# Eight cores, long convolution and ternary FFN: other places for the layer-norm pieces, the weight scaling and the first tile's passes

**Profile.** The page is one execution under the profiler, slowest core; times in us unless marked ns, Lnnn a source line. Parts: engine busy times, 40 slices in busy tenths (PEclk is TensorE's granted clock), DMA queues, the critical chain, the costliest instruction groups (busy, mean ns, idle before and its releaser), DMA issues.

```text
span 936.6 us, 13091 instructions; the slowest of 8 cores (924.3 to 936.6 us)
## 1 busy us (share of the span) xinstructions
PE 855.0 (91%) x4468; PEld 407.3 (43%) x4504; DVE 693.6 (74%) x922; ACT 641.6 (68%) x988; POOL 262.4 (28%) x212
## 2 busy tenths in 40 slices
PE   4779899999998988886599999999999999999996
PEld 1333344444444433333244444444444444444443
DVE  2666899888997768975568777777878777777863
ACT  4525878888886757639757666866677666866673
POOL 6030012243666666615311111211111211211110
PEclk9899999999999989988799999999999999999999
DMA  9993879978877666745201000000001010100001
GB/s 192 217 202 52 248 225 283 280 232 255 257 228 190 211 201 220 232 172 170 81 1 35 13 34 23 35 35 12 34 25 35 12 35 23 35 35 12 23 23 46
DMA packets 36881, 109.38 MB, mean 117 GB/s; under 512 B 4928, under 2 KB 7120, under 8 KB 36432
## 3 DMA queue, kind: packets, MB, share of 16 engines
q1 hardware_dynamic: 31104, 99.83, 34.6%
q0 software_dynamic: 4848, 8.67, 5.9%
q10 hardware_dynamic: 864, 0.04, 0.1%
HBM read 102.51 MB, written 14.69 MB: 125 GB/s over the span
## 4 chain that ended last, share of the span: by engine, by line
PE 45%; ACT 20%; issue 11%; DVE 9%; DMA 9%; POOL 4%; SPq 0%; ACTq 0%; POOLq 0%; DVEq 0%
PE ps L576 14%; PE ps L554 12%; PE ps L430 7%; ACT sqj L1108 4%; ACT xq2T L1048 3%; DMA stg<-w_t 3%; PE ps L529 3%; PE ps L437 3%; PE ps L518 2%; DMA Wg<-W_in 2%; DMA sc_w<-kept 2%; PE ps L497 2%; PE ps L496 2%; ACT r1s L1103 2%; ACT xpsq L1080 1%
## 5 line engine op out<-in xcount | busy, mean ns | idle before, releaser
L554 PE MATMUL ps<-wq,xq1T 128*128 128x512 fp8e4 x1024 | 232.2, 383 | 0.0
L1275 POOL TENSOR_SCALAR t2f<-r1s,asab 128x1024 f32<-128x1024 f32 x64 | 79.4, 1241 | 376.8 <-ACT r1s L1103 376.8
L554 PEld LDWEIGHTS ps<-wq,xq1T 128*128 128x128 bf16 x1024 | 100.2, 99 | 118.8 <-issue 4.1
L850 DVE TENSOR_TENSOR t2f<-t2f,nw2r 128x1024 f32<-128x1024 f32 x64 | 79.8, 1247 | 91.5 <-ACT sqj L1108 91.5
L430 PE MATMUL ps<-Wg,xnT 128*128 128x512 bf16 x601 | 140.1, 383 | 2.7 <-ACT xnT L1010 1.5
L1097 ACT ACTIVATE r1s<-ps,ch 128x1024 f32<-128x1024 f32 x64 | 71.2, 1113 | 88.2 <-PE ps L554 88.2
L576 PE MATMUL ps<-wq2a,xq2T 128*128 128x512 fp8e4 x512 | 115.7, 379 | 0.6 <-ACT xq2T L1048 0.6
L576 PE MATMUL ps<-wq2b,xq2T 128*128 128x512 fp8e4 x512 | 113.1, 380 | 0.0
L430 PEld LDWEIGHTS ps<-Wg,xnT 128*128 128x128 bf16 x624 | 60.8, 99 | 74.3 <-issue 5.5
L852 DVE TENSOR_REDUCE am<-t2f 128x1 f32<-128x1024 f32 x64 | 78.1, 1220 | 2.2
L576 PEld LDWEIGHTS ps<-wq2b,xq2T 128*128 128x128 bf16 x512 | 49.5, 98 | 56.9
(11 more groups left out here) (137 smaller groups left out, 1314.0 us busy)
## 6 DMA issues: line engine op xcount, KB each, us to landing
stg<-w_t SPq DMA_DIRECT2D x128, 512.0 KB, 6.7
out<-outb SPq DMA_DIRECT2D x16, 512.0 KB, 2.6
xr<-x_own SPq DMA_DIRECT2D x15, 512.0 KB, 9.3
Wg<-W_in POOLq DMA_DIRECT2D x24, 256.0 KB, 28.1
sc_xp<-xpo SPq DMA_DIRECT2D x16, 256.0 KB, 8.3
xp<-sc_xp SPq DMA_DIRECT2D x16, 256.0 KB, 2.7
Wo<-W_out POOLq DMA_DIRECT2D x8, 256.0 KB, 26.6
sc_w<-kept SPq DMA_DIRECT2D x16, 128.0 KB, 3.6
```

What stands on the lines that cost most here:

```text
L554: mm = e.matmul(half(i, h), xq1T[t % 2][:, dc * 128:(dc + 1) * 128], wq1[:, o:o + 512], start=(dc == 0), stop=(dc == 7))
L850: e.tensor_tensor(t2f[c][:], t2f[c][:], nw2r[:, c * 1024:(c + 1) * 1024], OP.mult)._wait_ge(sq2_set, u + 1).then_inc(t2_set, 1)
L1275: e.tensor_scalar(t2f[c][:], r1s[c % 2][:], asab[:, 0:1], asab[:, 1:2], OP.mult, OP.add)._wait_ge(relu2_set, u + 1).then_inc(h_set, 1)
```

**Old kernel.**

- time, median of 3: 940.25 us (940.0 to 940.35)
- profiled execution: 938.19 us, span of its slowest core 936.6 us (all cores 924.3 to 936.6)
- busy over the span: PE 855.0 us (91%), DVE 693.6 (74%), ACT 641.6 (68%), POOL 262.4 (28%)
- chain that ended last: PE 45%, ACT 20%, issue 11%, DVE 9%, DMA 9%, POOL 4%
- largest PE group: up projection, 128x512 fp8e4, 1024 matmuls, 232.2 us busy
- `stg` loads: 128 of 512 KB, 6.7 us from issue to landing (median)
- `xr` loads: 15 of 512 KB, 9.3 us
- `sc_xp` stores: 16 of 256 KB, 8.3 us

**Task.**

```python
def attn(x):                                   # x: (4, 4096, 1024)
    xn = layernorm(x) * gamma + beta
    v, x1, x2 = split(xn @ W_in + b_in, 3)     # W_in: (1024, 3072)
    y = v
    for k, gate in ((k0, x1), (k1, x2)):       # 128-tap causal filter per channel
        y = causal_conv(y, k) * gate
    return x + y @ W_out + b_out

def bitlinear(x, nw, w):                       # ternary weights, 8-bit activations
    h = rmsnorm(x) * nw
    s = 127 / max(abs(h));  hq = clip(round(h * s), -128, 127) / s
    m = mean(abs(w));       wq = clip(round(w / m), -1, 1) * m
    return hq @ wq.T

def ffn(x):
    h = bitlinear(x, norm1_w, w1)              # 1024 -> 4096
    h = act_scale * relu(h) ** 2 + act_bias
    return bitlinear(h, norm2_w, w2)           # 4096 -> 1024

x = layernorm(x + attn(x))
x = layernorm(x + ffn(x))
```

**Change tried.** On ScalarE, steps 3 to 17 take `ln1` after two pieces, `copy_re2` after five, `ln2` after six, where before `ln2` stood ahead of the pieces, `copy_re2` after four and `ln1` right behind it. GpSimd applies the first norm between the halves of its pieces and the second at the end of the step. Behind step 17, `relu`, `square` and `power` of tile 0 come ahead of the statistics of tiles 16 and 17, with `affine` and the stores set to match. In the head `filters(1)` goes behind `row_beta`, the scaling of the v weights and the tables go ahead of `normalise(2)`, and the third part of `W_in` is scaled by GpSimd instead of ScalarE. SyncE's program within the steps is as before.

```diff
@@ -302,7 +302,7 @@
     def has_v(i):
         return LEAD - 1 <= i and i + 1 < NALL
 
-    ring = [("filt", 0), ("filt", 1), ("t1", 0), ("filt", 2), ("filt", 3), ("t1", 1), ("row", 0),
+    ring = [("filt", 0), ("filt", 1), ("t1", 0), ("t1", 1), ("row", 0), ("filt", 2), ("filt", 3),
             ("v", 0), ("t1", 2), ("v", 1), ("t1", 3), ("row", 3), ("v", 2), ("t1", 4), ("v", 3),
             ("t1", 5), ("v", 4), ("t1", 6), ("v", 5), ("t1", 7), ("v", 6), ("row", 1), ("v", 7)]
     for i in range(1, NALL):
@@ -581,12 +581,12 @@
 
         filters(0)
         turn_xn(0)
-        filters(1)
         turn_xn(1)
         row_beta(0)
+        filters(1)
         proj_v(0)
+        row_bias(0)
         turn_xn(2)
-        row_bias(0)
         proj_v(1)
         turn_xn(3)
         row_bias(3)
@@ -896,15 +896,15 @@
         take_xnT(0)
         normalise(1)
         beta_cols()
+        take_xnT(1)
+        scale_wv()
+        tables()
+        normalise(2)
         filters(1)
-        take_xnT(1)
-        normalise(2)
-        scale_wv()
+        row(0)
         take_xnT(2)
         normalise(3)
-        row(0)
         eval_v(0)
-        tables()
         take_xnT(3)
         row(3)
         eval_v(1)
@@ -1010,12 +1010,12 @@
             e.activation(xnT_b(j)[:], psT[slot["t1", j]][:, 0:D], ACT.Identity)._wait_ge(
                 xn_turn, j + 1).then_inc(xnT_set, 1)
 
-        def scale_w(g):
+        def scale_w1():
 
             for c in range(8):
-                w = Wg[g][:, c * D:(c + 1) * D]
+                w = Wg[1][:, c * D:(c + 1) * D]
                 e.activation(w, w, ACT.Identity, scale=gamma_s[:, c:c + 1])._wait_ge(
-                    beta_mm, 8 * g + c + 1).then_inc(wg_set[g], 1)
+                    beta_mm, c + 9).then_inc(wg_set[1], 1)
 
         def copy_re1(j):
             if 2 <= j < 4:
@@ -1141,26 +1141,27 @@
         e.wait_ge(cc_set, 3)
         for j in range(LEAD):
             ln1(j)
-        scale_w(1)
+        scale_w1()
         copy_re1(1)
         copy_re1(2)
-        scale_w(2)
         for i in range(3, NALL):
             first, end = jobs_of(i)
+            a, b, c = (min(first + m, end) for m in (2, 5, 6))
             copy_re1(i)
-            if i >= 5:
-                ln2(i - 3)
+            work(first, a)
+            if LEAD <= i + 2 < NALL:
+                ln1(i + 2)
             if i == 17:
                 quant1(0)
-            mid = (first + end) // 2
-            work(first, mid)
+            work(a, b)
             copy_re2(i - 1)
             if i == 17:
                 for n in range(3):
                     w2_sign(n)
-            if LEAD <= i + 2 < NALL:
-                ln1(i + 2)
-            work(mid, end)
+            work(b, c)
+            if i >= 5:
+                ln2(i - 3)
+            work(c, end)
             if LEAD <= i + 2 < NALL:
                 take_xnT(i + 2)
         copy_re2(17)
@@ -1168,32 +1169,31 @@
         ln2(15)
         for n in range(3, 6):
             w2_sign(n)
-        ln2(16)
-        quant1(1)
-        w2_sign(6)
-        w2_sign(7)
         relu(0, 0)
         square(0, 0)
-        w2_sign(8)
+        w2_sign(6)
+        quant1(1)
         power(0, 0)
+        w2_sign(7)
         relu(0, 1)
         square(0, 1)
+        w2_sign(8)
+        power(0, 1)
+        take_xq1T(1)
         w2_sign(9)
         w2_sign(10)
-        power(0, 1)
-        take_xq1T(1)
         relu(0, 2)
         square(0, 2)
         w2_sign(11)
+        power(0, 2)
         w2_sign(12)
-        power(0, 2)
-        ln2(17)
         relu(0, 3)
         square(0, 3)
         w2_sign(13)
         power(0, 3)
         w2_sign(14)
         w2_sign(15)
+        ln2(16)
         for t in range(1, NT):
             quant2(t - 1)
             relu(t, 0)
@@ -1204,6 +1204,8 @@
             take_xq2T(t - 1, 0)
             take_xq2T(t - 1, 1)
             power(t, 1)
+            if t == 1:
+                ln2(17)
             relu(t, 2)
             square(t, 2)
             if t >= 2:
@@ -1291,6 +1293,10 @@
             e.dma_start(out=Wo[:, c * D:(c + 1) * D],
                         in_=W_out[c * 128:(c + 1) * 128, :]).then_inc(wo_in, 16)
         xadd(NHALO)
+        for c in range(8):
+            w = Wg[2][:, c * D:(c + 1) * D]
+            e.tensor_scalar(w, w, gamma_s[:, c:c + 1], None, OP.mult)._wait_ge(
+                beta_mm, c + 17).then_inc(wg_set[2], 1)
         for i in range(3, NALL):
             first, end = jobs_of(i)
             mid = (first + end) // 2
@@ -1300,33 +1306,33 @@
                 for n in range(5):
                     w2_round(n)
             work(first, mid)
+            if LEAD <= i + 2 < NALL:
+                normalise1(i + 2)
+            work(mid, end)
+            xadd(i)
             if i >= 5:
                 normalise2(i - 3)
-            work(mid, end)
-            xadd(i)
-            if LEAD <= i + 2 < NALL:
-                normalise1(i + 2)
         w2_round(5)
         normalise2(15)
         w2_round(6)
+        affine(0, 0)
         w2_round(7)
-        normalise2(16)
         w2_round(8)
-        affine(0, 0)
-        w2_round(9)
-        w2_round(10)
         affine(0, 1)
-        w2_round(11)
+        for n in range(9, 12):
+            w2_round(n)
+        affine(0, 2)
         w2_round(12)
-        affine(0, 2)
-        normalise2(17)
         w2_round(13)
         affine(0, 3)
         w2_round(14)
         w2_round(15)
+        normalise2(16)
         for t in range(1, NT):
             for c in range(4):
                 affine(t, c)
+                if (t, c) == (1, 1):
+                    normalise2(17)
 
 
     def sync_program(e):
@@ -1419,14 +1425,15 @@
         w2_next(3, 6)
         xp_store(15)
         w2_next(6, 9)
-        xp_store(16)
         w2_next(9, 11)
         wq2b_load(0)
         wq2b_load(1)
-        xp_store(17)
+        xp_store(16)
         for t in range(1, NT):
             if t + 1 < NT:
                 xp_load(t + 1)
+            if t == 1:
+                xp_store(17)
             if t >= 2:
                 store(t - 2)
         store(NT - 2)
```

**Predicted.** TensorE bounds the steps up to 240 us; after that waits for `xn` and, behind step 17, the late relu hold it. Terms 12 + 8 - 5 + 2 = 17 us gained give 924 us, range 909 to 939.

**Outcome.** Change in run time: +3.0%.

The changed kernel takes 968.45 us (median of 4, 963.27 to 970.85) where the kernel before takes 940.12 in the same executions: a ratio of 1.030, 95% interval 1.0244 to 1.0356, slower by some 28 us.

What follows compares the result with a forecast made beforehand.

Steps and rivals of the forecast that it cites:

- 12 won behind step 17: Transition behind step 17: with tile 0's passes ahead of the statistics, the relu starts some 12 us earlier; 12 us gained.
- 8 in the rounding steps: Rounding stage: `normalise1` four pieces earlier, loop of 21 to 22 us under the present 24 us a step; about 8 us gained.
- 2 in the head: Head: scaling of the third part of `W_in` leaves ScalarE; 2 us gained.
- 5 lost in the sum steps: Five or six sum steps, taking 20 us: the same loop costs about 1 us each; 5 us lost.
- the loop through ScalarE, GpSimd, SyncE and the transfer: Within steps: `xr` and later piece loads wait on SyncE for `normalise2`, moved to the step's end; 21 to 22 us a step.
- the credit for a wait: Rounding stage: the earlier `normalise1` takes away most of TensorE's 12.3 us of waits for `xn`.
- the one that carried the whole start over: Behind step 17: the relu's 12 us earlier start counted in full, minus nothing for norms falling into the steady tiles.
- The named way to the other side: All steps: 9.3 us `xr` landings, loop 23 us or more; sum steps lose 18, rounding gains nothing; 948 us; slower 0.10.

**Why the prediction was wrong.**

The forecast was 924 us, faster by 17 us: 12 won behind step 17, 8 in the rounding steps, 2 in the head, 5 lost in the sum steps. The kernel took 968.45 us against 940.12, ratio 1.030. Part by part the order inside the steps lost 21 us, the scaling on GpSimd 4, the earlier passes of tile 0 won 8, and the new order of the head, together with the rest, lost 13.

**Main cause: a wait in an in-order queue, moved from early in the step to its end.** The FFN weights pass through staging buffers in pieces, eight a step; GpSimd applies the second norm (`normalise2`), and SyncE issues all transfers in the order of its program. The prediction saw that SyncE waits for `normalise2` between the halves of a step's pieces and that this wait moves to the end. It priced the loop through ScalarE, GpSimd, SyncE and the transfer as 21 to 22 us for every step and set that against the step times. The step that failed is this one size for all steps: it looked at the loads alone. In steps 15 and 16 SyncE also issues the stores of the signed pieces, in the same program behind the same wait, and there are only two buffers for them. A store of a piece that was done at 361.7 us was issued at 370.00, and ScalarE stood still for it. With the order of the steps changed alone these two steps took 31.6 us each where they took 23.9, and the kernel 21 us more (959.36 us, ratio 1.0227). With SyncE's load and store of the norms moved behind the pieces as well, the kernel took 942.72 us, ratio 1.0008, and the two steps 43.6 us together where they had taken 63.3. That this wait is the cause of the loss in these two steps is shown; the store of the norm's result is the only entry there that waits for `normalise2`. They even took 4 us less than before, and since SyncE's new order was not tried with the old order of the steps, that much may be a gain of its own. In the steps ahead of them the load of the next input stands in the same place, and load and store were moved together and not told apart.

**Sum steps** (steps 3 to 10, which sum absolute values). Forecast 5 us lost, from the same loop. With the order of the steps changed alone the stretch from the start of step 4 to that of step 11 took 138.7 us against 130.6: 8 us lost, with 21.0 us a step where it was 19.4. The mechanism was right, and here the loop has the forecast length. ScalarE waited 14.0 us for pieces there. With SyncE's entries moved the 8 us were not won back (140.2 us): the wait for pieces became one of 18.5 us for the input tiles, whose load still stands behind `normalise2`.

**Rounding steps** (11 to 14). Forecast 8 us won, since the normalised tile `xn` comes earlier and TensorE waited 12.3 us for it, and the loop would take 21 to 22 us. The wait did vanish, and the steps still took 23.9 us each, 95.8 us as before. The failed term is the loop, sized too short, and with it the credit for a wait whose end let the next one show. With the order changed alone ScalarE's wait for rounded pieces went from 0.3 to 17.8 us and GpSimd's for pieces from 25.4 to 27.6 us. The chain of these steps was led by piece loads before (26.5%, and 12.3% GpSimd's rounding) and still is (27.3% and 26.9%).

**Behind step 17.** Forecast 12 us won. The relu did start 12.7 us sooner behind the 17th copy; the stretch to the first `xq2o` shrank by 9.9 us, and this part alone made the kernel 8 us faster (930.53 us, ratio 0.9916). The mechanism was right and the start of the relu sized right; of its 12.7 us 9.9 were left at the first `xq2o`, for which TensorE still waits 6.5 us (10.5 before), and some 8 at the end. The term that was too large is the one that carried the whole start over, and put nothing on the steady tiles: they took 1 us more.

**Head, the scaling.** Forecast 2 us won by freeing ScalarE. GpSimd's price for it was not in the sum: 22.6 us for eight pieces of 128x1024 bf16 in the changed kernel, and TensorE waited 6.4 us for the last. Alone it cost 4 us (942.3 us, ratio 1.0046). It also put off two additions on GpSimd beside which a VectorE normalisation had taken 4.99 us and not 0.80, and the first step began 4.9 us sooner; that this is why the cost was no larger is argued, since the two were not tried apart.

**Head, the order.** The forecast knew no price for it, and this is the second cause of the loss. Made alone it was worth 2 to 3 us in seven of eleven executions (ratio 0.9973) and cost some 20 us in four (957.15 to 961.98 us), each with two cores at 0.941 to 0.949. In the changed kernel two to six cores had 0.944 or less in every execution, at 968.45 us; with the old head and all else as in the change three executions had every core at 0.965 or more, at 951.86 to 956.47 us, and the median of its four was 955.17: 13 us less. On such a core the clock stood at 0.81 for nearly all of 48 to 192 us, on a core without it at 1.00, and the two cores of that execution end at 969.2 and 943.0 us. That the new head makes this frequent is shown (8 of 15 executions against 3 of 56 with the old one). It is not needed for it: with the old head and the scaling on GpSimd two of six executions had such cores. What in the new head starts it is open; no run told the density of its matmuls from the place of the filters' fp32 ones, and the changed kernel with the old head was measured on another chip than the new head alone.

**The named way to the other side** was this very loop at 23 us or more in every step, 948 us in all, with a chance of 0.10. It was right that the rounding steps gain nothing. It put 18 us on the sum steps, where 8 were measured, and nothing on the two steps with kept stores, where 15.5 were; the scaling and the clock were not in it. That its 948 us lie nearer to 968.45 than the forecast does is thus in part luck. Its chance was far too small for how near the two sides stood: 1 to 2 us a step apart, by an estimate from median landing times.

**What to carry to other kernels.**

When work is reordered on one engine, read the program of every in-order queue that waits for it, and list all that stands behind that wait in each stage, stores as well as loads: what is delayed is the whole tail of the queue. Moving the waiting entries behind the others gave back 21 us with no other edit, though it left 8 us in the steps where the late load itself was needed. Move a piece of work to another engine only with that engine's own duration for that type in hand; and measure the parts of a combined change alone, since here one part that was worth 8 us was hidden in a loss of 28. And look at every execution of a part, not at the median alone: the new head's median was 938.07 us, and four of its eleven executions took some 960.

**What the hardware showed that was not expected.**

- GpSimd took 2.83 us (2.827 to 3.432) for a 128x1024 bf16 to bf16 multiplication in place, and for the same number of elements from fp32 to bf16 with a multiplication and an addition (`normalise2`) 1.19 us at the least; the median of these was 1.20 us in the changed kernel and 2.07 us in the kernel before. For the first VectorE took 0.48 us and ScalarE 1.13.
- Besides 1.00 (2.4 GHz) and 0.50 (1.2 GHz; 0.51 from 104 to 112 us on core 0 of the changed kernel, behind a wait of 9.65 us without matmuls) the granted clock has a third level of 0.81, which stayed for over 100 us under steady matmuls, at 436 ns a matmul instead of 379. The Trainium skill (TensorE: Matmul & The Clock Gate, "Seeing it yourself") knows a state of 13/16 (81.2%) set by a peak-current limiter, for a whole die. The level agrees with these traces; but here cores 2 and 3 were at 0.938 and 0.943 while cores 0 and 1 of the same die kept 0.97 (the changed kernel, profiled execution), so not the whole die had it. Nor did it last as long as the load: from 205 to 245 us core 2 was at 1.00 with TensorE busy for 38.81 of 40 us.
